# A batch-normalisation exchange over two partition halves: statistics gathered by selection products, the power used as scale, the last shortcut added on TensorE, two stores for four

## The diff under test

- **Exchange.** `combine` no longer averages. For each half g a selection product takes the raw statistics of that half's partitions and writes them to both halves' partitions, so every channel has 8 groups of six numbers (48) in PSUM. Three quarters' groups go in one call, the last quarter's in a second. One `bn_aggr` over the 48 numbers in PSUM gives mean and variance. Epsilon, times 1024, is added beforehand to one sum of squares (for n = 1, after the first statistics of the convolution).
- **Scale.** `z0` is (x - mean) times gamma, so that the power itself is the scale of quarter 0 (`rstd` in L488 and L936). `bn_s` and `bn_b` for the other quarters move to POOL, three operations on one element a partition.
- **Last shortcut.** POOL computes `base` = input + value bias. In step 7 PE starts the accumulation with the product of an identity and `base` (fp32, 256 columns) ahead of the mixing products. DVE's statistics read PSUM, and ACT copies the result to `xs`.
- **Fillers.** `WARM[0]` (4) and `WARM[2]` (2) are no longer used.
- **Constants.** Two selection matrices, 256 more columns in the last constants' load.
- **Stores.** Two of 256 KB, each after one ACT and one DVE quarter.

```diff
+    for g in range(G):
+        k[:, K_OWN + g * P:K_OWN + (g + 1) * P] = same_c * (part[:, None] // C == g)
...
-            for k in range(PAIRS):
-
-                sp.wait_ge((res_act, res_dve)[k % 2], k // 2 + 1)
-                sp.dma_start(out[:, quarter(k)], res[:, k]).then_inc(stored, 16)
-            sp.wait_ge(stored, 16 * PAIRS)
+            for k in range(2):
+
+                sp.wait_ge(res_act, k + 1)
+                sp.wait_ge(res_dve, k + 1)
+                sp.dma_start(out[:, 2 * k * N:2 * (k + 1) * N].rearrange("p (a n) -> p a n", a=2),
+                             res[:, 2 * k:2 * (k + 1)]).then_inc(stored, 16)
+            sp.wait_ge(stored, 16 * 2)
...
+            pool.wait_ge(prm_in, 16)
+            pool.wait_ge(x_out, PAIRS)
+            nc.gpsimd.tensor_scalar(base[:], x_of(ITERS - 1), prm[:, P_BV1:P_BV1 + 1], 1.0,
+                                    ALU.add, ALU.mult).then_inc(base_out, 1)
...
-                nc.gpsimd.tensor_tensor(rstd[n][:], var[n][:], mh, ALU.pow).then_inc(rstd_out, 1)
+                nc.gpsimd.tensor_tensor(rstd[n][:], mv[n][:, 1:2], mh, ALU.pow).then_inc(rstd_out, 1)
                 pool.wait_ge(rstd_out, n + 1)
+                pool.wait_ge(z0_out, n + 1)
+                nc.gpsimd.tensor_tensor(bn_s[n][:], bn_t[n][:, 4:5], rstd[n][:], ALU.mult).then_inc(scale_out, 1)
+                pool.wait_ge(scale_out, n + 1)
+                nc.gpsimd.tensor_tensor(bn_b[n][:], mv[n][:, 0:1], bn_s[n][:], ALU.mult).then_inc(shift_part, 1)
+                pool.wait_ge(shift_part, n + 1)
+                nc.gpsimd.tensor_tensor(bn_b[n][:], bn_t[n][:, 5:6], bn_b[n][:], ALU.subtract).then_inc(shift0_set, 1)
...
+            act.wait_ge(last_stats, 1)
+            nc.scalar.activation(xs[LAYERS][:, quarter(PAIRS - 1)], mixed(ITERS - 1), ACT.Identity).then_inc(x_last, 1)
+            act.wait_ge(x_last, 1)
             for n in range(2):
-                act.wait_ge(scale_out, n + 1)
+                act.wait_ge(rstd_out, n + 1)
...
                                          scale=rstd[n][rows], bias=beta[rows]).then_inc(hi_out, 1)
...
                     pe.wait_ge(rows_out, ITERS)
+                    pe.wait_ge(base_out, 1)
+                    pe.wait_ge(id_in, 16)
+                    mm(mixed(i), ident, base[:], start=True, stop=False, skip_group_check=True)
...
-            def combine(n):
-
-                mm(pb_small[:, 0:2], kst[:, K_AVG:K_AVG + P], mv[n][:], start=True, stop=True)
-                mm(pb_small[:, 2:3], kst[:, K_DIF:K_DIF + P], mv[n][:, 0:1], start=True,
-                   stop=True).then_inc(comb_mm, 1)
+            def combine(n, some):
+
+                for g in range(G):
+                    last = mm(pb_small[:, (PAIRS * g + some.start) * 6:(PAIRS * g + some.stop) * 6],
+                              kst[:, K_OWN + g * P:K_OWN + (g + 1) * P],
+                              stats[n][:, some.start * 6:some.stop * 6], start=True, stop=True)
+                if some.stop == PAIRS:
+                    last.then_inc(comb_mm, 1)
...
-            keep_warm(WARM[0], pb_q)
-            pe.wait_ge(bn_v, 1)
-            pe.wait_ge(x_out, ITERS)
-            combine(0)
+            pe.wait_ge(x_out, ITERS - 1)
+            pe.wait_ge(stats0_out, PAIRS - 1)
+            combine(0, range(PAIRS - 1))
+            pe.wait_ge(last_stats, 1)
+            combine(0, range(PAIRS - 1, PAIRS))
             keep_warm(WARM[1], pb_q)
...
-            keep_warm(WARM[2])
-            pe.wait_ge(bn_v, 2)
-            combine(1)
+            pe.wait_ge(eps1_set, 1)
+            pe.wait_ge(stats_out, PAIRS - 1)
+            combine(1, range(PAIRS - 1))
+            pe.wait_ge(stats_out, PAIRS)
+            combine(1, range(PAIRS - 1, PAIRS))
             keep_warm(WARM[3])
...
-            add_shortcut(ITERS - 1)
-            statistics(3)
+            dve.wait_ge(pv_mm, ITERS)
+            ve.bn_stats(stats[0][:, 6 * 3:], mixed(ITERS - 1)).then_inc(last_stats, 1)
+            dve.wait_ge(last_stats, 1)
...
-                ve.bn_aggr(mv[n][:], stats[n][:]).then_inc(bn_v, 1)
...
                 dve.wait_ge(comb_mm, n + 1)
+                ve.bn_aggr(mv[n][:], pb_small[:, 0:2 * 6 * PAIRS]).then_inc(var_out, 1)
+                dve.wait_ge(var_out, n + 1)
...
-                step(ve.tensor_scalar(var[n][:], pb_small[:, 2:3], pb_small[:, 2:3],
-                                      BN_EPS if n == 0 else eps1[:], ALU.mult, ALU.add))
-                ve.tensor_tensor(var[n][:], pb_small[:, 1:2], var[n][:], ALU.add).then_inc(var_out, 1)
-                step(ve.tensor_copy(mean[n][:], pb_small[:, 0:1]))
...
-                ve.tensor_scalar(z0[n][:], src, mean[n][:], None, ALU.subtract).then_inc(z0_out, 1)
+                ve.tensor_scalar(z0[n][:], src, mv[n][:, 0:1], bn_t[n][:, 4:5], ALU.subtract,
+                                 ALU.mult).then_inc(z0_out, 1)
                 dve.wait_ge(rstd_out, n + 1)
-                ve.tensor_tensor(bn_s[n][:], t[:, 4:5], rstd[n][:], ALU.mult).then_inc(scale_out, 1)
-                dve.wait_ge(scale_out, n + 1)
...
+                    dve.wait_ge(stats_out, 1)
+                    ve.tensor_tensor(stats[1][:, M2:M2 + 1], stats[1][:, M2:M2 + 1], eps1[:],
+                                     ALU.add).then_inc(eps1_set, 1)
                     conv0_statistics(1)
```

More of the change, by code:

```diff
@@ L47 @@
 BN_EPS = 1e-5
+M2 = 2
 WARM = (4, 13, 2, 14, 3, 15)
@@ L72 @@
 K_EPSN = K_EXPO + Q
-K_COLS = K_EPSN + C
+K_OWN = K_EPSN + C
+K_COLS = K_OWN + G * P
 A_P0, A_V0, A_O0, A_P1, A_V1 = (P * n for n in range(5))
@@ L148, in build @@
         nscale = sb("nscale", [P, 1])
-        var = [sb(f"var{n}", [P, 1]) for n in range(2)]
         rstd = [sb(f"rstd{n}", [P, 1]) for n in range(2)]
@@ L160, in build @@
         z0 = [sb(f"z0{n}", [P, N]) for n in range(2)]
-        mean = [sb(f"mean{n}", [P, 1]) for n in range(2)]
         act32 = sb("act32", [P, FREE])
+        base = sb("base", [P, N])
         conv_in = [[sb(f"conv_in{n}{g}", [P, PAIRS, H + 2, WP], F16) for g in range(G)] for n in range(2)]
@@ L232, in build @@
         comb_mm = sem("comb_mm")
+        stats0_raw, stats0_out, eps1_set = sem("stats0_raw"), sem("stats0_out"), sem("eps1_set")
         var_out, rstd_out = sem("var_out"), sem("rstd_out")
         scale_out, shift0_set = sem("scale_out"), sem("shift0_set")
+        shift_part, eps_set = sem("shift_part"), sem("eps_set")
         act_out, hi0_out, hi1_out = sem("act_out"), sem("hi0_out"), sem("hi1_out")
@@ L488, in _ @@
                     nc.scalar.activation(padded(conv_in[n][g], rows, 0), img(z0[n][rows]), ACT.Relu,
-                                         scale=bn_s[n][rows], bias=beta[rows]).then_inc(hi_out, 1)
+                                         scale=rstd[n][rows], bias=beta[rows]).then_inc(hi_out, 1)
                 act.wait_ge(shift0_set, n + 1)
@@ L657, in mix @@
                         last = mm(mixed(i)[g * C:(g + 1) * C], vt[:, i % 2, t, g * C:(g + 1) * C],
-                                  probs[:, i % 2, g, t, :], start=(t == 0), stop=(t == CH - 1))
+                                  probs[:, i % 2, g, t, :], start=(t == 0 and i < ITERS - 1), stop=(t == CH - 1),
+                                  skip_group_check=(i == ITERS - 1))
                 last.then_inc(pv_mm, 1)
@@ L768, in _ @@
             conv(1, 1)
-            pe.wait_ge(bn_v, 3)
+            pe.wait_ge(bn_v, 1)
             mm(pb_small[:, 0:1], kst[:, K_AVG:K_AVG + P], mv[2][:, 0:1], start=True, stop=True).then_inc(comb_mm, 1)
@@ L888, in statistics @@
                 dve.wait_ge(x_out, ITERS - PAIRS + b + 1)
-                step(ve.bn_stats(stats[0][:, 6 * b:6 * b + 6], xs[LAYERS][:, b * N:(b + 1) * N]))
+                some = stats[0][:, 6 * b:6 * b + 6]
+                ve.bn_stats(some, xs[LAYERS][:, b * N:(b + 1) * N]).then_inc(stats0_out if b else stats0_raw, 1)
+                if b == 0:
+                    dve.wait_ge(stats0_raw, 1)
+                    ve.tensor_scalar(some[:, M2:M2 + 1], some[:, M2:M2 + 1], BN_EPS * PAIRS * N, None,
+                                     ALU.add).then_inc(stats0_out, 1)
             first_parts(0)
@@ L935, in first_inputs @@
                     dve.wait_ge(lo1_first, 1)
-                step(ve.tensor_scalar(act32[:, quarter(0)], z0[n][:], bn_s[n][:], bn_t[n][:, 5:6],
+                step(ve.tensor_scalar(act32[:, quarter(0)], z0[n][:], rstd[n][:], bn_t[n][:, 5:6],
                                       ALU.mult, ALU.add))
-                ve.scalar_tensor_tensor(bn_b[n][:], mean[n][:], bn_s[n][:], bn_t[n][:, 5:6], ALU.mult, ALU.subtract,
-                                        reverse1=True).then_inc(shift0_set, 1)
                 for g, (hi_out, lo_out) in enumerate(((hi0_out, lo0_out), (hi1_out, lo1_first))):
@@ L1001, in _ @@
                     low_part(0, 3)
-                    step(ve.tensor_scalar(eps1[:], einv[:], BN_EPS, None, ALU.mult))
```

(6 more changed lines are left out.)

6 lines of the change are left out of this document (4 added, 2 removed).

## The program it belongs to

```python
x = attention0(x, Wq, bq, Wk, bk, Wv, bv, Wo, bo, gamma)  # gamma * out + x
x = attention1(x, Wq, bq, Wk, bk, Wv, bv)                 # x + out
# residual block
out = relu(batch_norm(x, gamma0, beta0))     # over images and pixels, eps 1e-5
out = conv3x3(out, E0 * sign(w0))            # E0 = mean |w0|
out = relu(batch_norm(out, gamma1, beta1))
x   = conv3x3(out, E1 * sign(w1)) + x
# whitening of 4 groups of channels: mean, 4x4 covariance, Cholesky,
# triangular solve, then a 4x4 mix with weight and bias
```

## Baseline

| what | value |
|---|---|
| median of 2 runs | 77.74 us (77.36 to 78.12) |
| the profiled execution's own time | 77.17 us |
| its span in the trace | 75.3 us, 1573 instructions |
| busy: PE / PEld / DVE / ACT / POOL | 62.9 / 34.2 / 52.6 / 46.2 / 25.2 us |
| chain that ended last | PE 45%, DVE 21%, ACT 12%, issue 8%, POOL 8% |
| granted TensorE clock | 1.00 |
| DMA | 2.57 MB, mean 34 GB/s |

### Its profile

How to read it: one execution, slowest core, us unless ns; L and a number is a source line. 1 busy time by engine, 2 the same in 40 slices (tenths; PEclk the granted TensorE clock), 3 DMA queues, 4 the chain that set the end, 5 groups by cost and what they waited for, 6 DMA issues and landing times.

```text
span 75.3 us, 1573 instructions
## 1 busy us (share of the span) xinstructions
PE 62.9 (83%) x512; PEld 34.2 (45%) x512; DVE 52.6 (70%) x143; ACT 46.2 (61%) x134; POOL 25.2 (34%) x61
## 2 busy tenths in 40 slices
PE   5977875589998999888859999799899899999900
PEld 2233532245553545344425453585445676764300
DVE  0039799577978787877994958898588994277420
ACT  1611589769898989899959108930069593545520
POOL 7003318811748475822020720550024700007100
PEclk9999999999999999999999999999999999999999
DMA  0898900000000000000000000000000000000044
GB/s 6 231 249 181 355 15 0 0 0 0 0 0 9 4 0 0 4 4 0 0 0 9 0 0 0 0 0 9 0 0 0 0 0 0 0 9 0 0 139 140
DMA packets 2455, 2.57 MB, mean 34 GB/s; under 512 B 400, under 2 KB 2064, under 8 KB 2448
## 3 DMA queue, kind: packets, MB, share of 16 engines
q1 hardware_dynamic: 2160, 2.28, 10.1%
q10 hardware_dynamic: 288, 0.20, 0.8%
HBM read 1.95 MB, written 0.52 MB: 33 GB/s over the span
## 4 chain that ended last, share of the span: by engine, by line
PE 45%; DVE 21%; ACT 12%; issue 8%; POOL 8%; POOLq 0%; DVEq 0%; ACTq 0%
PE bank L560 9%; ACT bank L438 7%; PE bank L657 7%; PE bank L570 5%; PE bank L709 5%; PE bank L594 3%; DVE cut L853 3%; PE bank L641 3%; DVE conv_in L953 3%; DVE conv_in L959 3%; ACT conv_in L488 2%; PE bank L734 2%; PE bank L742 2%; PE bank L626 2%; PE bank L631 2%
## 5 line engine op out<-in xcount | busy, mean ns | idle before, releaser
L560 PE MATMUL bank<-const-bfloat16-1.0 128*128 128x512 bf16 x62 | 16.6, 405 | 0.8 <-PEq L1130 0.8
L438 ACT ACTIVATE bank<-bank,negmax 128x256 f32<-128x256 f32 x32 | 14.3, 446 | 1.2 <-DVE negmax L843 1.0
L843 DVE TENSOR_REDUCE negmax<-bank 128x2 f32<-128x512 f32 x16 | 10.3, 683 | 1.4 <-PE bank L610 1.3
L709 PE MATMUL bank<-conv_in,taps 128*64 128x256 f16 x144 | 9.8, 279 | 1.4 <-DVE conv_in L959 0.8
L560 PEld LDWEIGHTS bank<-const-bfloat16-1.0 128*128 128x128 bf16 x62 | 6.2, 108 | 7.6 <-issue 2.7
L709 PEld LDWEIGHTS bank<-conv_in,taps 128*64 128x64 bf16 x144 | 7.3, 109 | 3.8 <-DVE conv_in L959 2.0
L451 ACT ACTIVATE probs<-bank 128x512 f32<-128x512 f32 x16 | 8.6, 589 | 0.6 <-PE bank L631 0.5
L657 PE MATMUL bank<-probs,vt 128*64 128x256 f32 x64 | 8.7, 391 | 0.0
L853 DVE TENSOR_SCALAR cut<-bank,prm 128x256 f32<-128x256 f32 x8 | 3.8, 481 | 6.4 <-PE bank L570 6.4
L488 ACT ACTIVATE conv_in<-z,bn_t,bn_s 64x256 f16<-64x256 f32 x4 | 2.4, 601 | 9.3 <-DVE bn_s L986 9.3
L570 PE MATMUL bank<-x,aw 128*128 128x256 f32 x16 | 6.1, 465 | 0.6 <-DMA x<-x_in 0.4
(11 more groups left out here) (128 smaller groups left out, 103.6 us busy)
## 6 DMA issues: line engine op xcount, KB each, us to landing
cw<-conv_w SPq DMA_DIRECT2D x2, 288.0 KB, 4.3
x<-x_in SPq DMA_DIRECT2D x4, 128.0 KB, 3.1
out<-res SPq DMA_DIRECT2D x4, 128.0 KB, 1.9
kst<-consts SPq DMA_DIRECT2D x1, 324.0 KB, 4.8
aw<-attn_w ACTq DMA_DIRECT2D x1, 128.0 KB, 2.7
aw<-attn_w SPq DMA_DIRECT2D x1, 128.0 KB, 3.9
half<-select SPq DMA_DIRECT2D x1, 96.0 KB, 3.3
kst<-consts SPq DMA_DIRECT2D x1, 64.5 KB, 3.9
```

Of the source, the lines that this page charges most:

```text
L438: nc.scalar.activation(part, part, ACT.Exp, bias=negmax[:, i % 2, n:n + 1], accum_out=total[:, i % 2, n:n + 1]).then_inc(total_out, 1)
L560: mm(bank[:], filler, filled, start=True, stop=True)
L709: last = mm(img(pb_conv[n][q][lanes(g), 0:N]), taps[n][:, k, :], conv_in[n][g][:, q, dy:dy + H, dx:dx + W], start=(k == 0), stop=(k == TAP ...
L843: ve.tensor_reduce(negmax[:, i % 2, g * CH:(g + 1) * CH], pb_s[(2 * i + g) % 3][:].rearrange("p (t n) -> p t n", t=CH), AX.X, ALU.max, neg ...
```

## On the chip

The changed kernel takes 76.7 us (median of 11 runs, 75.02 to 77.75) against 77.35 (10 runs). A second series on one chip gave 0.974 (0.971 to 0.978). The change is worth some 1.5 to 2 us; 1.2 had been forecast.

A forecast was written before the change was run, and what follows sets the result against it. The prediction took a chain of hand-overs, no single engine, as the bound. Gains of 0.30 + 0.50 + 0.40 = 1.20 us, off the 77.54 us mean of three known times, gave 76.3 us; range 75.3 to 77.4.

The forecast's parts named there:

- faster by over 2%: Outcome class for the whole kernel: faster by more than about 1.55 us, given chance 0.18.
- Part A: First exchange, from the last attention mixes to ACT's first activation: ACT starts at 45.15 against 45.45, gain 0.30 us.
- the identity product at 0.63: On PE ahead of pair 7's mix: the product delays that mix by 0.63 us, from 40.73 to 41.36.
- Next late is PE's own queue: Before the first exchange: weight sums, then three groups' products (0.50 us) keep PE until 43.35, the last group following.
- stops mattering: DVE's 16-column copy of 0.67 us, before the first exchange, is over at 42.26, before DVE is ready at 42.58.
- Part B: Second exchange, up to the second convolution's normalisation: ACT starts at 54.75 against 55.25, gain 0.50 us.
- the cap that was named: Before the second convolution: 14 fillers free PE near 56.5, convolution due at 56.59, limiting that stage's gain to about 0.6.
- Part C: Stores at the end: two of 256 KB for four, data ending at 74.02 against 74.40, gain 0.40 us.
- Rival 3: POOL's three small operations in both normalisations are held up, losing 0.4 us a stage: 77.1 us, chance 0.08.
- Rival 4: More gained: aggregates at 0.26 for 0.40, twice, and stores at 0.6; gain 1.7, 75.8 us, chance 0.14.
- Rival 5: TensorE's clock falls to 1.2 GHz around the first exchange, 13 fillers taking twice 3.00 us: 79.1 or more, chance 0.05.
- Rivals 1 and 2: First exchange gains nothing, PE's small passes being longer: 76.6 us, chance 0.12; long stores gain nothing: 76.7 us, chance 0.12.

The follow-up runs named there:

- late sums: Changed kernel with the identity product a step earlier, plus weight-sum products moved behind the exchange, 10 and 12 fillers; ratio 0.979 against the kernel before.
- one start filler: Changed kernel with early identity product, weight sums behind the exchange and base tensor kept, plus a filler between the first two projections; ratio 0.965 against the kernel before.

## Afterwards

### Why the prediction was right, and where it was not

The direction, the three places and the path through each held, and 76.7 us lies in 75.3 to 77.4. The gain is larger than the 1.2 of the sum: 1.55 in the traces. So the ratio, 0.976, fell among "faster by over 2%", which had been given 0.18; the interval of the first series (to 0.981) still touches the 2% line, that of the second does not. That 76.7 lies so near the 76.3 of the forecast is in part luck: of the eleven executions three took 75.02 to 75.47, about the range's lower end, and eight took 76.39 to 77.75, so the scatter of the starts hid the gain that the sum had missed.

*Part A* was mis-sized: 0.55, not 0.30. The term that failed is the identity product at 0.63. It displaced mix 7 by 0.43 (mix 7 at 1.77 after mix 6, not 1.34), and that is 0.20 of the 0.25 by which the part was short. The row it was taken from the earlier trace rows is followed by a product with a wait of its own in the program, so the 0.63 probably holds more than the product's length: the same projection ahead of a filler takes 0.54 from start to start (5.22 to 5.76, in the rows of the next section), and the identity product 0.52. The statistics from PSUM began 1.15 after mix 7, not the 1.22 of the shortcut, and the exchange took 1.14 from its first product to the aggregate in place of 1.21 (0.07 less). The aggregate took 0.38 against 0.40. "Next late is PE's own queue" held, as the fillers put back show. What the part did not see is that the identity product was a loss, and it said that the copy's stall "stops mattering" without seeing that the new wait pattern removes it.

*Part B* held: 0.59 against 0.50, its steps each within 0.1: the power 8.63 after ACT's first activation against 8.70, ACT 0.03 after the power's end against 0.05. The fillers did come to bind, a little before the cap that was named, and hid behind DVE.

*Part C* held at 0.42 to 0.45 against 0.40. The data began about 0.8 after the issue, as taken; it moved at up to 389 GB/s, more than the 341 taken.

*POOL's operations* ran 0.19 each and ended at 45.40, 0.53 before ACT's next quarter (45.93), against 0.47 forecast. Rival 3 did not occur here; that one of the two engines holds up the other showed at two other places, DVE's copy (0.67) and the power without gamma in `z0` (0.72). Rival 4 came nearest, though not by its price: the aggregate took 0.38. Rival 5 is excluded: 13 fillers took 3.00 as before, at a granted clock of 1.00. Rivals 1 and 2 fell by S1 and S4.

### What the runs showed of the hardware, not expected

**The spread between the traces goes with the length of TensorE's products in the first 20 us.** The second projection (two fp32 passes, 256 columns) and the filler behind it, in order of time on PE, of the kernel before (5.2 to 5.9 us):

```profile
5.22 0.70 PE L570 MATMUL bank<-x,aw 128*128 128x256 f32 x2 [0.43 <-DMA x<-x_in]
5.76 0.38 PE L560 MATMUL bank<-const-bfloat16-1.0 128*128 128x512 bf16 x1
```

and in the first trace of the changed kernel, with the product after them (3 to 7.5 us):

```profile
5.34 1.22 PE L593 MATMUL bank<-x,aw 128*128 128x256 f32 x2 [0.70 <-DMA x<-x_in]
6.35 0.63 PE L583 MATMUL bank<-const-bfloat16-1.0 128*128 128x512 bf16 x1
6.78 0.63 PE L603 MATMUL bank<-cut,half 128*128 128x256 bf16 x2
```

The same products take 1.22 and 0.63, and stay long until about 12 us. Of the fourteen traces, seven had short products from the third projection (7.3 to 7.9 us) at the latest and reached mix 6 at 38.87 to 39.39; in five that projection still took 1.22 and mix 6 came at 40.34 to 40.74. The profile prints a granted clock of 1.00 in both, so here the durations are the evidence that it is the level of 1.2 GHz against that of 2.4. The Trainium skill (TensorE: Matmul & The Clock Gate, "Seeing it yourself") warns that the clock events in a profile have been unreliable; these rows agree. The other two (without identity product, and late sums) had short products at first and then a granted 0.50; windows of the late sums' trace (same columns as above):

```profile
14.00:16.00 2.00, 1.40 (x8) 0.57 (x10) 1.57 (x4) 0.66 (x3) 0.85 (x4) 0.62 0.00 0
16.00:18.00 2.00, 2.00 (x10) 1.04 (x7) 0.87 (x2) 1.97 (x10) 0.00 (x0) 0.50 0.00 0
```

and of PE in order of time, 16 to 20 us, at that granted 0.50:

```profile
18.46 0.63 PE L603 MATMUL bank<-cut,half 128*128 128x256 bf16 x2
```

This is the product of 6.78 above, with the same 0.63; at 13.20 in this trace, ahead of the fall, it takes 0.39. The two reached mix 6 at 41.27 and 41.86, 2.0 and 2.6 us after the middle of the seven (39.27). But for the one start filler all of these kernels are alike up to the last attention steps, and long and short starts came with the same kernel (40.74 and 39.17), so it is no effect of an edit. What decides which kind an execution becomes was not settled.

### What to carry to other kernels

Work moved to an engine should be placed in a gap of that engine and not where its result is used: the identity product cost 0.25 us at its place of use and brought 0.43 over that a step earlier. A wait for one's own last instruction can let another engine come first and hold the next one up; 0.1 us of waiting cost 0.27 here. A filler that is free while its engine waits is not free any more once work is moved there: behind the four ahead of the exchange PE still waited 0.19 before the change, and in the changed kernel they would cost 0.78 us. And where executions differ by more than the change, compare stretches between landmarks in the traces: they repeated to 0.03 us while whole times spread over 2.
